# A dilated-kernel convolution with group normalisation: banks marked once, statistics merged, the normalised image in two column planes

**Trace summary.** The page is one execution under the profiler, slowest core; times in us unless marked ns, Lnnn a source line. Parts: engine busy times, 40 slices in busy tenths (PEclk is TensorE's granted clock), DMA queues, the critical chain, the costliest instruction groups (busy, mean ns, idle before and its releaser), DMA issues.

```text
span 372.7 us, 9633 instructions
## 1 busy us (share of the span) xinstructions
PE 330.5 (89%) x3426; PEld 206.7 (55%) x3426; DVE 301.7 (81%) x418; ACT 245.4 (66%) x361; POOL 99.1 (27%) x222
## 2 busy tenths in 40 slices
PE   2811799999999999999999999999999999999990
PEld 2600455666656665666655665666556665656560
DVE  6139599989898988989898989899898989898331
ACT  2297786868586785958585858678695858380110
POOL 6002405041424232240504142423224050415000
PEclk9965599999999999999999999999999999999996
DMA  8832608989899989899998989997999976676704
GB/s 144 147 60 57 181 2 183 182 199 204 187 198 194 204 165 216 152 215 173 204 194 189 200 175 197 179 217 150 210 165 215 161 185 138 158 168 164 163 1 86
DMA packets 128424, 61.30 MB, mean 164 GB/s; under 512 B 122228, under 2 KB 122260, under 8 KB 128404
## 3 DMA queue, kind: packets, MB, share of 16 engines
q1 hardware_dynamic: 117108, 25.34, 42.3%
q0 software_dynamic: 9216, 35.30, 41.6%
q10 hardware_dynamic: 2080, 0.40, 0.6%
HBM read 12.88 MB, written 12.85 MB: 69 GB/s over the span
## 4 chain that ended last, share of the span: by engine, by line
PE 60%; DVE 12%; issue 10%; ACT 1%; DVEq 0%
PE ps_s L713 19%; PE ps_x L713 18%; PE ps_eo L713 17%; DVE part L451 4%; DVE xs L447 3%; PE ps_y L696 2%; PE ps_x L696 2%; PE ps_y L713 2%; DVE result L451 2%; PE ps_stat L665 1%; ACT std L297 1%; DVE rtmp L420 1%; DVE rinv L414 1%; DVE scale L425 1%; DVE rtmp L418 1%
## 5 line engine op out<-in xcount | busy, mean ns | idle before, releaser
L642 POOL DMA_DIRECT2D xb<-xs x192 | 92.9, 491 | 244.0 <-ACT xs L322 129.7
L713 PE MATMUL ps_s<-xs,w 128*64 128x392 f16 (+1 forms) x576 | 108.6, 339 | 7.2 <-DVE part L451 5.9
L713 PE MATMUL ps_s<-xb,w 128*64 128x392 f16 (+1 forms) x576 | 108.4, 339 | 6.3 <-DMA xb<-xs 6.3
L713 PEld LDWEIGHTS ps_s<-xs,w 128*64 128x64 f16 x576 | 61.9, 111 | 37.7 <-issue 10.4
L309 ACT ACTIVATE xn<-xraw,offset,scale 96x784 f32<-96x784 f32 x64 | 67.2, 1049 | 19.6 <-DVE offset L427 18.3
L713 PE MATMUL ps_x<-xs,w 128*64 128x392 f16 x384 | 71.2, 342 | 0.0
L713 PE MATMUL ps_x<-xb,w 128*64 128x392 f16 x384 | 71.2, 342 | 0.0
L713 PE MATMUL ps_eo<-xb,w 128*64 128x392 f16 (+1 forms) x384 | 70.7, 342 | 0.0
L713 PE MATMUL ps_eo<-xs,w 128*64 128x392 f16 (+1 forms) x384 | 70.7, 342 | 0.0
L713 PEld LDWEIGHTS ps_s<-xb,w 128*64 128x64 f16 x576 | 61.7, 111 | 8.6 <-DMA xb<-xs 6.7
L713 PEld LDWEIGHTS ps_eo<-xs,w 128*64 128x64 f16 x384 | 41.7, 112 | 27.2 <-issue 6.5
(11 more groups left out here) (87 smaller groups left out, 437.6 us busy)
## 6 DMA issues: line engine op xcount, KB each, us to landing
xb<-xs POOLq DMA_DIRECT2D x96, 180.0 KB, 4.3
xb<-xs POOLq DMA_DIRECT2D x96, 179.0 KB, 4.8
out<-result SPq DMA_DIRECT2D x128, 98.0 KB, 3.4
xraw<-x SPq DMA_DIRECT2D x124, 98.0 KB, 5.8
xraw<-x ACTq DMA_DIRECT2D x4, 98.0 KB, 3.6
wnat<-L_conv_weight SPq DMA_DIRECT2D x1, 36.0 KB, 1.9
pts<-L_conv_P ACTq DMA_DIRECT2D x2, 1.1 KB, 1.9
biascol<-L_conv_bias SPq DMA_DIRECT2D x1, 0.5 KB
```

Of the source, the lines that this page charges most:

```text
L642: pool.dma_start(dst[32 * g:32 * g + 32, 0:run - QP * past], src[32 * f:32 * f + 32, QP * past:run]).then_inc(shifted[par][b], DMA)
L713: last = pe.matmul(into[p:p + HALF, :, :, 0:wide], w[:, n // 2, s, q, t, :], xs_or_xb[:, par, s, n % 2, :, t:t + ROWS, q:q + wide], start= ...
```

**Timings so far.**

- time, median of three runs: 374.69 us (374.63 to 374.84)
- the profiled execution: 374.54 us, span 372.7 us
- busy over the span: PE 330.5 us (89%), DVE 301.7 (81%), ACT 245.4 (66%), POOL 99.1 (27%)
- busy from 181 to 201 us: PE 19.59 us, DVE 18.03, ACT 14.99, POOL 5.71, DMA share 1.05, 189 GB/s
- busy from 80 to 100 us: PE 19.85 us, DVE 17.96, ACT 15.01, POOL 6.07, DMA share 0.96, 200 GB/s
- granted TensorE clock: 1.00 from 60 us on, 0.80 from 40 to 60 us, 0.52 from 20 to 40 us
- DMA queues, share of 16 engines: x and out 42.3%, xb 41.6%

**Computes.**

```python
def reference(x, weight, P, bias):          # x (32, 32, 56, 56), weight (32, 32, 9), P (2, 32, 9)
    # group normalisation with 32 groups of one channel: over the 56 x 56 plane of each image and channel
    xn = (x - mean(x)) / sqrt(var(x) + 1e-5)
    # each of the 9 weights of an (out, in) pair is spread bilinearly over 4 taps of a 7 x 7 kernel, at P
    kern = scatter_add(zeros(32, 32, 7, 7), corners(P), weight * fraction)
    return x + conv2d(xn, kern, stride 1, padding 3) + bias
```

**Modification.**

- `ps_x` and `ps_y` are marked once, in the prologue, by products of zeros that are closed (`stop=True`), and no more in each unit; the seeds then wait for the last reader of the bank itself. Eight such products into `ps_y` stand ahead of all else on TensorE.
- The sums and the squares lie side by side in `moments`, and one call of TensorE folds the variance of unit u+2 and the mean of unit u+3, for each half of the partitions apart. The mean of a unit is so taken one step earlier, and the order of ScalarE and VectorE within a step changes.
- `xn` is held as two planes, odd and even columns, which eight ScalarE instructions for a unit write where there were four; the differences read with half the step.
- `eo` and `part` hold the two phases side by side, so that the combinations go by column and then by phase, and write `result` with a step of two elements where it was four.
- The prologue: points and weights are loaded by GpSimd's queue, a 32 x 32 identity is built apart, the mean of unit 0 is folded ahead of the last chunk of kernel products, and VectorE brings the kernel out of PSUM in ScalarE's place. The last store is issued by two queues. GpSimd's shifts go in another order.

```diff
@@ -65,8 +65,10 @@
         junk = sb("junk", [128, 2, PER, PLANE], fp16)
-        xsum = sb("xsum", [128, PER], fp32)
-        ssq = sb("ssq", [128, PER], fp32)
+        moments = sb("moments", [128, 2 * PER], fp32)
+        ssq = moments[:, 0:PER]
+        xsum = moments[:, PER:2 * PER]
         negmean = sb("negmean", [128, PER], fp32)
@@ -76,7 +78,8 @@
         offset = sb("offset", [128, PER], fp32)
-        xn = sb("xn", [128, 2, XLINES, WPAD], fp32)
+        xn = sb("xn", [128, 2, 2, XLINES, WPAD // 2], fp32)
         d = sb("d", [128, 2, XLINES, WPAD // 2], fp32)
@@ -84,8 +87,8 @@
         m11 = sb("m11", [128, N], fp32)
-        eo = sb("eo", [128, 2, N], fp32)
-        part = sb("part", [128, 2, 2, N], fp32)
+        eo = sb("eo", [128, N, 2], fp32)
+        part = sb("part", [128, 2, N, 2], fp32)
         result = sb("result", [128, 2, PER * PLANE], fp32)
@@ -179,6 +184,24 @@
                             dram_rows(x, u, m, g)).then_inc(x_loaded[r], DMA)
+        def mean_fold(u):
+            return (1, 3)[u] if isinstance(u, int) and u < 2 else u + 2
+        def var_fold(u):
+            return 2 if isinstance(u, int) and u == 0 else u + 3
+        def put(queue, u, par, m, g):
+            queue.dma_start(dram_rows(out, u, m, g),
+                            result[32 * g:32 * g + 32, par, PLANE * m:PLANE * (m + 1)].rearrange(
+                                "c (n w) -> c n w", w=SIDE)).then_inc(stored[par], DMA)
+        def last_store(queue, first):
+            queue.wait_ge(combined, OUTS * UNITS)
+            for m in range(PER):
+                for g in (first, first + 2):
+                    put(queue, UNITS - 1, (UNITS - 1) % 2, m, g)
         def width(s):
@@ -188,7 +211,7 @@
             if i == 1:
-                return xn[:, par, :, 3:4 * width(s):4]
+                return xn[:, par, 0, :, 1:2 * width(s):2]
             return d[:, i // 2, :, 1:2 * width(s):2]
@@ -205,11 +228,11 @@
         def pair_of(t):
-            return t[:, :, 0:N]
+            return t[:, :, 0:N].rearrange("p k n -> p n k")
         def two_phases(flat, k):
-            return flat.rearrange("p (n k) -> p k n", k=4)[:, k::2, :]
+            return flat.rearrange("p (n k) -> p n k", k=4)[:, :, k::2]
         SUMS = [((1, 2), 0, 1), ((3, 4), 3, 3)]
@@ -280,13 +298,16 @@
                 act.wait_ge(x_loaded[r], LOAD * (nth + 1))
-                act.wait_ge(mean_in_psum, u)
+                if not isinstance(u, int) or u > 0:
+                    act.wait_ge(folded, mean_fold(u - 1))
                 for m in range(PER):
...
                 act.wait_ge(negmean_ready, u + 1)
+                if not isinstance(u, int) or u > 0:
+                    act.wait_ge(folded, var_fold(u - 1))
                 for m in range(PER):
@@ -306,10 +327,11 @@
                         line = SLOTS * m + slot
-                        act.activation(xn[a:b, r % 2, line:line + ROWS, PAD:PAD + SIDE],
-                                       image(r, m)[a:b, :].rearrange("p (n w) -> p n w", w=SIDE),
-                                       ACT.Identity, bias=offset[a:b, m:m + 1],
-                                       scale=scale[a:b, m:m + 1]).then_inc(normalised, 1)
+                        for k in range(2):
+                            act.activation(xn[a:b, r % 2, k, line:line + ROWS, 1:1 + SIDE // 2],
+                                           image(r, m)[a:b, k::2].rearrange("p (n w) -> p n w", w=SIDE // 2),
+                                           ACT.Identity, bias=offset[a:b, m:m + 1],
+                                           scale=scale[a:b, m:m + 1]).then_inc(normalised, 1)
             def high(u, par, s, count, first=False):
@@ -328,29 +350,32 @@
                                scale=scales[:, 1:2]).then_inc(m11_ready, 1)
-            def seed(u, r, k):
-                act.wait_ge(started, 2 * u + k + 1)
+            def seed(u, r, k, first=False):
+                if first:
+                    act.wait_ge(marked, k + 1)
+                else:
+                    act.wait_ge(combined, OUTS * (u - 1) + (3, 5)[k])
                 photo = xraw[:, PER * r:PER * (r + 1), :].rearrange("p m n -> p (m n)")
-                act.activation(pair_of((ps_x, ps_y)[k]).rearrange("p k n -> p n k"),
-                               two_phases(photo, k).rearrange("p k n -> p n k"),
+                act.activation(pair_of((ps_x, ps_y)[k]), two_phases(photo, k),
                                ACT.Copy, scale=scales[:, 2:3]).then_inc(seeded, 1)
...
                     high(u + 1, a, *BATCHES[0], first=first)
-                    high(u + 1, a, *BATCHES[1], first=first)
-                middle(u, first)
-                seed(u, h, 0)
                 if stats:
...
                 if nxt:
+                    high(u + 1, a, *BATCHES[1], first=first)
+                middle(u, first)
+                seed(u, h, 0, first)
+                if early:
+                    sums(u + 3, (h + 3) % RING, nth)
+                if nxt:
                     for batch in BATCHES[2:]:
                         high(u + 1, a, *batch, first=first)
-                seed(u, h, 1)
-                if early:
-                    sums(u + 3, (h + 3) % RING, nth)
+                seed(u, h, 1, first)
                 if stats:
@@ -358,36 +383,29 @@
             root(0)
-            sums(1, 1, 0)
-            act.wait_ge(xn_zeroed, 4)
+            act.wait_ge(xn_zeroed, 6)
             normalise(0, 0, first=True)
-            act.wait_ge(scales_ready, 1)
-            for t, pair in enumerate((ps_eo, ps_x)):
-                act.wait_ge(kern_in_psum, 2 * t + 2)
-                act.activation(kern[:, :, :, t, :].rearrange("p j q (r o) -> p r (j q) o", r=2),
-                               pair[:, :, 0:256].rearrange("p r (v o) -> p r v o", o=CH),
-                               ACT.Copy, scale=scales[:, 0:1]).then_inc(kern_ready, 1)
+            def filter_high(n):
+                act.wait_ge(filt_summed, (3, 1, 0, 2, 0)[n])
+                act.wait_ge(kern_ready, 2)
+                src, dst = filters(n)
+                act.activation(flat(w[:, 0, dst]), flat(src), ACT.Copy).then_inc(whi_ready, 1)
             act.wait_ge(edges_zeroed, 2)
             high(0, 0, *BATCHES[0], first=True)
-            high(0, 0, *BATCHES[1], first=True)
-            squares(1, 1)
-            def filter_high(n):
-                act.wait_ge(filt_summed, (3, 1, 0, 2, 0)[n])
-                src, dst = filters(n)
-                act.activation(flat(w[:, 0, dst]), flat(src), ACT.Copy).then_inc(whi_ready, 1)
             filter_high(0)
             filter_high(1)
-            high(0, 0, *BATCHES[2], first=True)
-            high(0, 0, *BATCHES[3], first=True)
+            high(0, 0, *BATCHES[1], first=True)
+            sums(1, 1, 0)
             filter_high(2)
...
             filter_high(4)
-            high(0, 0, *BATCHES[4], first=True)
-            high(0, 0, *BATCHES[5], first=True)
+            for batch in BATCHES[2:]:
+                high(0, 0, *batch, first=True)
+            squares(1, 1)
+            sums(2, 2, 0)
             root(1)
-            sums(2, 2, 0)
             normalise(1, 1, first=True)
@@ -431,12 +452,14 @@
                 dve.wait_ge(normalised, NORMS * (u + 1))
-                less(e[:, 1, :, :, 0:QS], xn[:, par, :, 1:4 * QS + 1:4], 4, xn[:, par, :, 3:4 * QS:4])
+                less(e[:, 1, :, :, 0:QS], xn[:, par, 0, :, 0:2 * QS:2], 2, xn[:, par, 0, :, 1:2 * QS:2])
             def differences(u, par):
...
                 dve.wait_ge(normalised, NORMS * (u + 1))
-                less(d[:, :, :, 0:half], xn[:, par, :, 0:2 * half:2], 2, xn[:, par, :, 1:2 * half:2])
+                even = xn[:, par, 1, :, 0:half]
+                before = bass.AP(tensor=even.tensor, offset=even.offset - 1, ap=even.ap)
+                less(d[:, :, :, 0:half], before, 1, xn[:, par, 0, :, 0:half])
             def second_differences(u, i):
@@ -451,7 +474,7 @@
             def twice(ap):
-                return ap.unsqueeze(1).broadcast_to([128, 2, N])
+                return ap.unsqueeze(2).broadcast_to([128, N, 2])
             def outs_0(u):
@@ -479,43 +502,45 @@
                 add(two_phases(result[:, par, :], 1), pair_of(ps_y), part[:, 1])
-            def step(u, h, nth, nxt, stats):
+            def step(u, h, nth, nxt, stats, early):
                 a = 1 - h
...
                     differences(u + 1, a)
-                if stats:
-                    mean(u + 2)
-                if nxt:
+                    low(u + 1, a, *BATCHES[0])
+                    low(u + 1, a, *BATCHES[1])
                     second_differences(u + 1, 0)
                     second_differences(u + 1, 2)
-                    low(u + 1, a, *BATCHES[0])
                 outs_0(u)
                 if nxt:
-                    low(u + 1, a, *BATCHES[1])
+                    low(u + 1, a, *BATCHES[2])
                 outs_1(u)
+                if stats:
+                    spread(u + 2)
```

(186 more changed lines are left out.)

**Predicted.** The prediction took TensorE to set the pace of the 16 units. From 374.7 us it subtracted 23 for the units, 4 for the prologue and 2.5 for the end, giving 345 us, range 338 to 358.

**After the run.** Run time went down by 8.5%.

| | before | after |
|---|---|---|
| median time | 374.66 us (374.50 to 374.84, 4 runs) | 343.21 us (341.14 to 344.04, 4 runs) |
| ratio to before | | 0.9152, interval 0.9106 to 0.9198 |
| profiled execution, its span | 374.54 us, 372.7 us | 344.04 us, 342.2 us |
| busy over the span: PE, DVE, ACT | 330.5, 301.7, 245.4 us | 304.3, 264.0, 258.6 us |

The account below looks back on a forecast made before the run.

Parts of the forecast that it names:

- The main term: In the 16 units: markings, one statistics product and a VectorE wait removed, 1.45 us per unit, 23 us in all.
- The two markings of PSUM banks by products of zeros: On TensorE in each unit: taking out the zero products for ps_x and ps_y saves 0.86 us.
- The third part of the forecast for a unit: In each unit: VectorE's statistics no longer stand before outs_3, ending TensorE's wait of about 0.4 us for the ps_s combination.
- the net gain of the statistics: On TensorE in each unit: one statistics product of about 0.3 us goes, 0.2 us net because of the split in halves.
- The forecast of VectorE: VectorE per unit: shorter steps speed up differences, low part and result; busy time falls from 18.0 to about 15.7 us.
- the way to a slower kernel: VectorE's five combinations, alternating PSUM banks, take twice 1.03 us or more; unit some 21.5 us, time 390 us; slower given 0.06.
- The prologue's term: Before the first unit: first mean moved ahead of the last eight kernel products, differences shortened; first convolution starts 4 us earlier.
- eight normalising instructions: On ScalarE: the eight instructions cost some 0.3 us more, off the path.
- The milder rival of the prediction: DMA engines at 0.96 to 1.05 really occupied: unit not much below 19.5 us, time 358 us; no separate chance given.
- The end: At the kernel's end: a shorter last combination and two queues for the last store save 2.5 us.

**Why the prediction was nearly right in the sum, and wrong in three of its terms.**

The time was forecast at 345 us and came out at 343.2. The sum was 23 us from the units, 4 from the prologue and 2.5 from the end; measured were 29.3 (in the fifteen units behind the first), 0 and 1.3 in the profiled executions. The main term was too small and the two others too large, so that the sum came within 2 us is in good part luck.

**What made it faster.** The main cause is that TensorE's sequence of products sets most of the unit, and the change shortened that sequence and let the other engines keep up. Of the 20.1 us of a unit 2.4 went in the units that run undisturbed, to 17.7, in which TensorE works without a wait. The two markings of PSUM banks by products of zeros are the largest part. They were forecast at 0.86 us, the time of their products; they cost 1.11 to 1.14, since what stands behind them is slower too. In the new kernel with the marks put back the stream behind the first marking took 4.25 us in place of 4.12, and the statistics product behind the second held the chain for 0.21 us in place of 0.07. Putting them back into the kernel after made its unit 18.86 us where it was 17.72. The last two units of the kernel before, which have no statistics, show the same without an argument on other engines: 18.99 and 18.74 us with marks, 17.88 and 17.63 when the old kernel marks once. Marking once, alone, took the old kernel from 374.5 to 360.9 us, 13.6 of the 31.5 us. The third part of the forecast for a unit, 0.4 us in which TensorE waited for VectorE's combination of `ps_s`, came true: the wait was 0.41 us in the unit read, and in the undisturbed units after there is none. Which of the edits ended it wasn't run.

That marking once is enough follows from the Trainium skill, page "PSUM — Partial Sum Buffer", section "The four PSUM rules": writes by VectorE and ScalarE neither set nor clear the bits by which TensorE accumulates, so a bank once written by a product takes a seed by ScalarE from then on. The kernel's code rests on it in every unit; no run here tested the bits by themselves.

**Why it isn't all TensorE's.** Already before, 5.9 us of each unit's chain of waits went over VectorE and the root of the statistics. Marked once, the old kernel's unit went to 19.22 us, 0.90 less and not 1.11, and its chain goes from one unit to the next through VectorE, ScalarE's root and the statistics. The rest, from 19.22 to 17.7 us, came from the new order, the merged and divided statistics product, and the layouts together. Of it two parts were run alone. Dividing the statistics product by halves of the partitions is worth 0.30 us a unit and 4.4 us in all (344.3 us undivided against 339.9, both with ScalarE's seed of `ps_y` moved ahead of the sums). The forecast put the net gain of the statistics at 0.2 us; two products of 0.31 us each became one call that holds the chain for 0.07, a gain of 0.55 us. With both layouts as before, the new kernel takes 346.6 us, so they give 3.4 us by the medians (1.7 between the profiled executions): the mean unit is 18.24 us there, with VectorE busy for 98% of a stretch of 20 us. What order and merging give one by one wasn't run.

**The forecast of VectorE held.** Its busy time fell by 37.7 us in 16 units, 2.36 us each, where the differences and the combinations were forecast to fall by 2.3. The combinations now alternate between two PSUM banks at each element and still take 1.03 us, so the way to a slower kernel (twice that time, 390 us) didn't open. That estimate was also too high by its own numbers: five pieces of 1.03 us more on top of 15.7 are 20.9 us of VectorE a unit, not 21.5. The Trainium skill, page "SBUF — State Buffer", section "Door 1: The DMA port swizzle", gives SBUF lines of 16 bytes, with full rate as long as two accesses fall into a line, so that a step of 16 bytes would cost and one of 8 not. This trace agrees: 900 differences took 1.83 us at 16 bytes and 1.09 at 8, the result 1.68 and 1.03.

**The prologue's term failed: 4 us forecast, none measured.** The forecast had the first convolution start 4 us earlier, because the first mean no longer waits behind all products that build the kernel. That was right at its head (the first mean came at 15.2 us in place of 16.65), but I followed VectorE and TensorE from there and not ScalarE. First, eight normalising instructions take 5.5 to 5.7 us and not 0.3 us more than four; each of 392 columns takes 0.70 us from start to start where one of 784 takes 1.05, so halving the columns saves only a third. In the prologue this lies on the path, twice, though reading from a plane with half the step gives a part of it back. With the old layouts the way from the first mean to TensorE's return from its pause, told below, is 0.87 us shorter (33.69 us against 34.56); the rest of the 1.45 us by which that first unit ended earlier is an earlier first mean. When that mean comes looks like chance: in six kernels with nearly the same instructions ahead of it, it came between 14.33 and 15.77 us. Second, TensorE began the first stream only at 38.3 us, since the statistics of the next units stand ahead of it in its order and waited until then for ScalarE's sums (39.2 us before, so 0.9 us was gained). Third, TensorE then worked through its first streams at full clock and stood idle for 3.3 us until ScalarE, busy with the next image, had moved `ps_s` out at 49.7 us. In the stretch from 50 to 54 us the granted clock was 0.50, 1.2 GHz, and 0.79 in the next. The old kernel ran its first streams at half clock, had no such pause (4.00 us busy in each of the stretches from 42 to 50 us), and was at 1.00 from 50 us on. It started later and ended at the same time. How much of it is the clock one run shows: with the marks put back into the later units the clock stayed at 1.00 through a pause of 3.87 us, and the first unit ended at 61.4 us, 2.9 earlier; that kernel's first mean also came 0.9 us earlier, so 2 us of the 2.9 are the clock's. The profiled execution of the new kernel is also the slowest of its four: two others took 341.14 and 342.39 us at a mean granted clock of 0.956 and 0.960, against 0.945. Without traces of them it isn't shown whether their prologue lost less.

**A wait that nobody forecast.** The sums of unit u+3 were moved ahead in ScalarE's order, so they want their image some 6 us earlier within the unit (5.8 us after its first product and not 12.1), while its load is still issued only once the seed of `ps_y` has freed the buffer. The sums waited for it in nine units; in the four where the wait was 1.56 to 1.69 us, the unit was 0.9 to 1.3 us longer than the usual 17.7. With the seed moved ahead of the sums the waits and the long units vanished, and the time fell from 343.2 to 339.9 us. The milder rival of the prediction, DMA engines that are full and hold a unit at 19.5 us, fell by the units of 17.7 us, by the same run and by the profile after: their share was already 0.96 to 1.05 at 189 to 200 GB/s before, and with the same share they now move 207 to 213. So the share was no measure of the room they had here.

**The end** gave 1.3 us and not 2.5: the last combination is 0.57 us shorter and the issue of the last store went from 5.29 us on one queue to 3.3 us on two, 2 us, of which only 0.7 reached the end. Why the rest did not, was not tried.

**The part that the title names, two planes by eight instructions,** is a small gain of 2.1 us (341.96 us in one plane, 339.87 in two, both with the earlier seed), and as far as the trace of a unit shows, not by VectorE's busy time but by a path. The difference `e` stands between the end of a unit's products and the statistics of the unit after next; at 1.88 us it brings the sums to TensorE just too late. The two planes save 0.26 us in each unit. In the prologue they cost 0.84 us from the first mean to TensorE's return; the 1.2 us by which the first unit ended earlier with one plane is this and the chance of the first mean and of the clock.

**What to carry to other kernels.**

When TensorE runs its stream without a gap, price everything in it by the length of the units with and without it, and not by its own duration: the short products of zeros cost up to a third more here than their rows say, and a small product that arrives with its input ready and half the width may cost almost nothing. When work is moved ahead in an engine's order, look at what frees its buffer as well, for the load of it has to move ahead too. A gain in an early stage is real only if each engine's own order there is followed to the end of the first unit; here an earlier start ran into a pause of 3.3 us, and the clock behind it was half.

**What the runs showed of the hardware.**

- Halving the columns of a ScalarE instruction that reads and writes fp32 in SBUF (784 to 392 columns, from a step of one to a step of two in the source) takes it from 1.05 us to 0.70 us from start to start.
- Two fp32 products over 64 columns of weights each, one behind the other in a stream of such products, held the chain for 0.07 us; one over 128 columns for 0.32 us, with 0.07 us more for the stream behind it. If their input was only just ready, the divided pair held it for 0.25 to 0.28 us too, and directly behind the products of zeros for 0.21.
- VectorE reads from two PSUM banks in turn, element by element, at the rate of one bank (784 elements in 1.03 us either way).
- After a pause of 3.87 us in the prologue TensorE was granted 1.00 in one kernel (with the marks put back), and after pauses of 2.99 to 3.85 us 0.50 in four others. From its return to the end of the first unit it took 12.53 us in the first and 14.39 to 14.55 in the four.
